# Second attention: maxima folded into the stacked operands, and stack loads by pairs

## The chip, the cores and the metric

The kernel runs on one core of a Trainium2 chip. The metric is the device time of one execution in microseconds. TensorE, VectorE, ScalarE, POOL (GpSimd) and SP have each their own instruction stream and are ordered only by semaphores. SP issues DMAs.

## The reference

Two transformer blocks over x of 8 x 256 tokens and 128 features: attention with 16 heads of 8 features that keeps the 27 largest scores of a row, a mixture of 16 experts with capacity 160, a second attention with rotated q and k, and an MLP. What the change touches is the second attention:

```python
q, k = _apply_rope(q, S), _apply_rope(k, S)          # (8, 16, 256, 8) each
attn = jnp.einsum('bhqd,bhkd->bhqk', q, k) / SCALE
attn = jax.nn.softmax(attn, axis=-1)
out = jnp.einsum('bhqk,bhkd->bhqd', attn, v)
```

## The kernel before, in words

**Operands.** A float32 product is made of bf16 products: q and k are each split into three bf16 parts of 8 rows (`part` on ScalarE, `leave` on POOL), written to DRAM (`parts_d`) and read back by SP as stacks of 72 rows (`STACK`): rows of q hold part a three times, rows of k hold all three parts three times, so one product over the stack sums all nine pairs of parts. The stacks live in `ring`, which the expert stage uses for weights. Slots for 8 iterations (`SLOTS1`) hold 4 head rows (`JH`) each of q, and 32 rows further on of k. Rows 64 to 127 are zeroed beforehand: by ScalarE ahead of the first attention, and by VectorE's `clear_slot` as each expert's slot comes free.

**Iterations.** The second attention has 32 iterations, one per batch and group of four heads. Its engines run a pipeline of steps. In step `it`, TensorE (`attention1`, `step`) makes in this order: `turned_scores` of iteration it-2 for heads 0 and 1; `scores1` of `it`, first half; `turn_peaks` of it-1; `turned_scores` for heads 2 and 3; `scores1`, second half; `sum_values` of it-3; `turn_back` of it-4. `scores1` are plain scores, from which VectorE's `max_half` takes the row maxima. POOL's `split_peaks` splits these into three bf16 parts, `turn_peaks` turns them into a 12x256 tile in PSUM, and ScalarE's `save_pkT` copies it to `pkT`. `turned_scores` are the transposed scores less the maxima: for each head one product of `sel` (12 rows of -1 and 0) with `pkT` (512 columns, L1010), and two of 256 columns with the stacks (L1013), all into one bank. ScalarE's `exps` read them. `sum_values` multiplies by the values that POOL's `stage_v` has staged. It shares a PSUM bank with the turned maxima and so waits for `pkT_saved`. ScalarE's `save_ot`, `turn_back`, and VectorE's `reciprocals` and `contexts` end an iteration.

**Loads.** SP's `load_batch` stores the six pieces of a batch's parts (L318), waits until they have landed, and issues four group loads (`load_stack`), each three DMAs for q (L330) and one for k (L333). A load waits until its slot is free (`st_done`), and until the load two before it has landed.

TensorE runs its steps 6 to 31 in a hardware loop of two steps, the other engines likewise.

Of the kernel before, what the change touches and what calls it, by code (L numbers as in the profile page):

```python
# [12 lines left out]
P = 128  # L13
# [33 lines left out]
PEAKS = PARTS * JH  # L47
UT = JH * KT
# [4 lines left out]
def build(nc, x, w0, bqk0, bv0, bo0, gate, w1, w2, w5, bqk1, bv1, bo1, ffw1, ffb1, ffw2, ffb2,  # L53
          ident_d, cos_d, sin_d, triu_d, rev_d, spill_d, sel_d, out):

    with ExitStack() as ctx:
# [78 lines left out]
        sel_f = e_sb[0:PEAKS, 0, 0:2, :].rearrange("p u n -> p (u n)").rearrange("p (j n) -> p j n", j=JH)  # L135
# [76 lines left out]
        stack_in = [pair("stack_in0"), pair("stack_in1")]  # L212
        stored = sem("stored")
# [27 lines left out]
        ps_pkT = ps[0:PEAKS, 6, SEQ:2 * SEQ]  # L241
        ps_ctx = ps[:, 7, 0:SEQ]
# [28 lines left out]
        SETUP = 9  # L271
        ROUTE, SLOT = 8, 8
        NORMS = {"qkv0": 0, "gates": 1, "qkv1": 2, "mlp": 3}
# [7 lines left out]
        def left_of(L, b):  # L281
            return left[L][:, :, tokens(b % 2)]

# [15 lines left out]
        def _(sp):  # L299
# [9 lines left out]
            for dst, src in ((bv_b[0][:], bv0.partition_broadcast(P)), (sel_f, sel_d), (bo_b[0][:], bo0.partition_broadcast(P))):  # L309
                sp.dma_start(dst, src).then_inc(consts_in, 16)  # L310
# [25 lines left out]

            def load_batch(L, b):

                for a in range(PARTS):
                    store_part(L, b, a)  # L340
                sp.wait_ge(parts_out[L], 16 * 2 * PARTS * (b + 1))
                for g in range(GROUPS):
                    load_stack(L, b * GROUPS + g)
# [54 lines left out]
        def _(pool):  # L398
# [120 lines left out]
            def serve1():  # L519
# [9 lines left out]
                step(0, 0)  # L529
                step(0, 1)  # L530
                for c in range(1, CHUNKS):
                    start = (c - 1) * ITERS // CHUNKS + 2
                    for n in range(2 * PARTS):
                        step((start + n) // 2, (start + n) % 2)
                        if n % PARTS < PARTS - 1:
                            leave(1, 2 * c + n // PARTS, n % PARTS)
                    for t in range(c - 1, CHUNKS if c == CHUNKS - 1 else c):
                        add_bias(2, t, bo_b[1])
                    with pool.Fori(start // 2 + PARTS, ITERS // 2 if c == CHUNKS - 1 else start // 2 + 4) as h:
                        step(h, 0)  # L540
                        step(h, 1)
# [13 lines left out]
            pool.wait_ge(consts_in, 16 * 3)  # L555
# [37 lines left out]
        def _(act):  # L593
# [59 lines left out]
            def save_pkT(L, h, p):  # L653
# [5 lines left out]
                nc.scalar.activation(pkT[0:PEAKS, p, :], ps_pkT, ACT.Copy).then_inc(pkT_saved[L], 1)  # L659
# [59 lines left out]
            def attention1():  # L719
# [11 lines left out]
                def last(it):  # L731
                    step(it // 2, it % 2)

                for it in range(2):
                    last(it)
                for c in range(1, CHUNKS):
                    start = (c - 1) * ITERS // CHUNKS + 2
                    for n in range(2 * PARTS):
                        last(start + n)
                        part(1, 2 * c + n // PARTS, n % PARTS)  # L740
                    with act.Fori(start // 2 + PARTS, ITERS // 2 if c == CHUNKS - 1 else start // 2 + 4) as h:
                        step(h, 0)
                        step(h, 1)
                for it in range(ITERS, ITERS + LAG):
                    last(it)
# [84 lines left out]
        def _(pe):  # L830
# [156 lines left out]
            def scores1(h, p, hp):  # L987

                it = 2 * h + p
                if hp == 0:  # L990
                    pe.wait_ge(stack_in[1][p], 16 * 4 * (h + 1))
# [3 lines left out]
                for jj in range(2):  # L995
                    q, k = stacked(h, p, 2 * hp + jj)
                    for qt in range(KT):
                        mm = nc.tensor.matmul(dst[:, 2 * jj + qt, :], q[:, qt * P:(qt + 1) * P], k, start=True, stop=True)  # L998
                mm.then_inc(scores_done[1], 1)

            def turned_scores(L, h, p, j):

                n = JH * (2 * h + p) + j
                if j == 0:
                    pe.wait_ge(pkT_saved[L], 2 * h + p + 1)
                if j >= 2 or since(h, p, 1):
                    pe.wait_ge(pt_done[L], n - 1)
                q, k = stacked(h, p, j)
                out = ps[:, 4 + j % 2, :]
                nc.tensor.matmul(out.rearrange("p (a n) -> p a n", a=KT), sel[:, j, :],  # L1010
                                 pkT[:, p, :].unsqueeze(1).to_broadcast([P, KT, SEQ]), start=True, stop=False, skip_group_check=True)
                for kt in range(KT):
                    mm = nc.tensor.matmul(out[:, kt * SEQ:(kt + 1) * SEQ], k[:, kt * P:(kt + 1) * P], q,  # L1013
                                          start=False, stop=(L == 1 and kt == KT - 1), skip_group_check=True)
# [8 lines left out]
            def turn_peaks(L, h, p):  # L1023
# [5 lines left out]
                if since(h, p, LAG + L):  # L1029
                    pe.wait_ge(ot_saved[L], it - LAG + 1 - L)  # L1030
                for qt in range(KT):
                    mm = nc.tensor.matmul(ps_pkT[:, qt * P:(qt + 1) * P], pk[:, p, :, :, qt].rearrange("p a j -> p (a j)"), ident_b[:],  # L1032
# [65 lines left out]
            def attention1():  # L1098
                def step(h, p):
# [16 lines left out]
                for it in range(6):  # L1116
                    step(it // 2, it % 2)
                with pe.Fori(3, ITERS // 2) as h:
                    step(h, 0)
                    step(h, 1)  # L1120
                step(ITERS // 2, 0)
                pe.wait_ge(pkT_saved[1], ITERS)
                for it in range(ITERS + 1, ITERS + LAG):
# [101 lines left out]
        def _(dve):  # L1225
# [439 lines left out]
```

## Time and profile before

| | |
|---|---|
| median of 3 runs | 927.92 us (925.80 to 929.47) |
| the profiled execution | 935.35 us, span 933.5 us |
| mean granted TensorE clock | 0.908 |
| busy over the span | PE 75%, DVE 76%, ACT 62%, POOL 46% |
| first attention | about 30 to 575 us |
| experts and routing | about 575 to 680 us |
| projections of the second attention | about 675 to 704 us |
| second attention | about 704 to 880 us |
| MLP | about 880 to 933 us |

PE is a matmul, PEld a weight load, DVE is VectorE, ACT is ScalarE, SPq the DMA issues of SP. L12 is line 12 of the kernel. Times of a trace count from the start of its span. The DMA share is the mean busy share of the core's 16 DMA engines.

### The profile page before, as it was taken

To read this page: it belongs to the slowest core of one execution; us is meant where nothing else is said; L and a number is where in the kernel's file an instruction comes from. 1 tells how busy PE (TensorE), PEld (TensorE's weight loads), DVE (VectorE), ACT (ScalarE), POOL (GpSimd) and SP (SyncE) were. 2 spreads that over 40 slices of the span, in tenths; PEclk is the share of its full clock that TensorE was granted. 3 is DMA by queue.
4 is the path that set the end of the run, shared out by engine and by line. 5 is a ranking of instruction groups with operands and counts; after the bars stand their busy time and mean duration, and the time that the engine had idled before them with its cause. 6 is when DMAs were issued, how large, how long until landed. Compare 5 with 4: busy or idle time off the path is not lost.

```text
span 933.5 us, 17798 instructions
## 1 busy us (share of the span) xinstructions
PE 698.3 (75%) x4889; PEld 404.7 (43%) x4936; DVE 706.4 (76%) x2398; ACT 576.7 (62%) x1693; POOL 432.6 (46%) x739
## 2 busy tenths in 40 slices
PE   6567778787677776877787765297365999998877
PEld 3233434344344444444344433297133544454545
DVE  6599999999999999999999993145475555555452
ACT  5577878888687887777877872022143656565521
POOL 3255646474564764636565366240755423241130
PEclk9798988989899998899988998599597999999989
DMA  2233010010000100100010101162102222221001
GB/s 77 74 122 101 22 41 17 18 39 14 27 30 19 38 26 26 31 17 24 21 50 24 41 29 58 39 201 66 45 29 75 75 74 74 73 86 58 1 12 34
DMA packets 46952, 44.96 MB, mean 48 GB/s; under 512 B 4748, under 2 KB 34444, under 8 KB 46872
## 3 DMA queue, kind: packets, MB, share of 16 engines
q1 hardware_dynamic: 44568, 37.74, 13.0%
q0 software_dynamic: 2304, 6.29, 2.3%
q8 instruction: 33, 0.54, 0.2%
q14 instruction: 47, 0.39, 0.1%
HBM read 33.01 MB, written 11.01 MB: 47 GB/s over the span
## 4 chain that ended last, share of the span: by engine, by line
DVE 39%; PE 21%; DMA 11%; ACT 8%; issue 8%; POOL 6%; SPq 6%; POOLq 0%; DVEq 0%; ACTq 0%
DVE rest L1290 8%; DVE top L1285 6%; DMA ring<-parts_d 6%; DVE top L1271 6%; DVE top L1278 6%; DVE top L1296 5%; ACT sign L669 5%; SPq L330 4%; DMA parts_d<-hT 2%; PE ps L1045 2%; PE ps L978 2%; PE ps L1169 2%; SPq L318 2%; PE ps L926 2%; POOL xn_all L572 2%
## 5 line engine op out<-in xcount | busy, mean ns | idle before, releaser
L431 POOL TENSOR_SCALAR drop<-s_sb,thr 128x256 bf16<-128x256 f32 x256 | 230.6, 920 | 164.6 <-DVE thr L1345 164.5
L669 ACT ACTIVATE sign<-s_sb,top 128x256 bf16<-128x256 f32 x512 | 253.3, 496 | 44.8 <-DVE top L1271 43.3
L978 PE MATMUL ps<-sign,far_b 128*128 128x512 bf16 x209 | 86.2, 412 | 87.3 <-DVE top L1296 69.3
L1353 DVE TENSOR_REDUCE row_max<-ps 128x4 f32<-128x1024 f32 x64 | 78.3, 1224 | 57.6 <-PE ps L998 55.8
L979 PE MATMUL ps<-ones_b,low_b 128*128 128x512 bf16 x256 | 104.1, 407 | 17.6 <-ACT sign L669 15.5
L1010 PE MATMUL ps<-pkT,sel 128*128 128x512 bf16 x256 | 102.2, 399 | 19.3 <-ACT pt_sb L650 11.3
L1271 DVE MAX8 top<-s_sb 128x8 f32<-128x256 f32 x256 | 95.5, 417 | 19.5 <-ACT s_sb L679 19.1
L1290 DVE MATCH_REPLACE8 rest<-top,ps 128x256 f32<-128x256 f32 x256 | 105.6, 420 | 0.0
L983 PE MATMUL ps<-ring 128*128 128x256 bf16 x512 | 104.9, 289 | 0.0
L1013 PE MATMUL ps<-ring 128*128 128x256 bf16 (+1 forms) x512 | 104.0, 286 | 0.0
L1296 DVE MAX8 top<-rest 128x8 f32<-128x256 f32 x256 | 99.3, 421 | 0.0
L1285 DVE MAX8 top<-ps 128x8 f32<-128x256 f32 x256 | 96.8, 422 | 3.1 <-PE ps L983 3.0
L1278 DVE MAX8 top<-ps 128x8 f32<-128x256 f32 x256 | 95.6, 417 | 1.9 <-PE ps L983 1.9
L669 ACT ACTIVATION_READ_ACCUMULATOR sign<-s_sb,top 128x1 f32 x512 | 95.6, 187 | 0.0
L978 PEld LDWEIGHTS ps<-sign,far_b 128*128 128x128 bf16 x256 | 26.1, 102 | 135.3 <-ACT sign L669 67.5
L983 PEld LDWEIGHTS ps<-ring 128*128 128x128 bf16 x512 | 52.8, 103 | 69.6 <-issue 15.9
L679 ACT ACTIVATE s_sb<-ps 128x512 f32<-128x512 f32 x128 | 73.7, 576 | 6.7 <-PE ps L968 5.3
L659 ACT ACTIVATE pkT<-ps 12x256 bf16<-12x256 f32 x64 | 23.7, 370 | 86.8 <-PE ps L1032 86.7
L650 ACT ACTIVATE pt_sb<-ps 128x512 f32<-128x512 f32 x128 | 71.9, 587 | 4.7 <-PE ps L1013 4.4
L439 POOL COPY v_st<-v_all 128x72 f32<-128x72 f32 (+1 forms) x64 | 16.1, 251 | 126.6 <-PE ps L1045 126.6
L650 ACT ACTIVATE e_sb<-ps 128x512 f32<-128x512 f32 x128 | 71.7, 586 | 4.9 <-PE ps L1019 3.4
L1013 PEld LDWEIGHTS ps<-ring 128*128 128x128 bf16 (+1 forms) x512 | 51.4, 100 | 37.7 <-issue 9.4
(160 smaller groups left out, 1276.4 us busy)
## 6 DMA issues: line engine op xcount, KB each, us to landing
ring<-parts_d SPq DMA_DIRECT2D x192, 48.0 KB
ring<-parts_d SPq DMA_DIRECT2D x64, 144.0 KB
parts_d<-hT SPq DMA_DIRECT2D x96, 64.0 KB, 2.5
ring<-in_w SPq DMA_DIRECT2D x16, 256.0 KB, 3.0
ring<-in_w POOLq DMA_DIRECT2D x16, 256.0 KB, 3.9
dispatched<-zero_rows SPq DMA_DIRECT2D x1, 1280.0 KB, 8.3
xg<-dispatched SPq DMA_DIRECT2D x4, 320.0 KB, 5.1
expert_out<-y_sb SPq DMA_DIRECT2D x16, 80.0 KB, 2.4
```

The costliest lines, as they stand in the source:

```text
L431: ins = nc.gpsimd.tensor_scalar(drop[:, j, qt, :], s_sb[:, p, u, :], thr[:, p, u:u + 1], None, ALU.is_lt)
L650: nc.scalar.activation(pt1[p][:, j].rearrange("p a n -> p (a n)"), ps[:, 4 + j % 2, :], ACT.Exp, scale=SCALE)\
L669: ins = nc.scalar.activation(sign[:, r, j % 2, qt, :], s_sb[:, p, u, :], ACT.Sign, scale=-1.0, bias=top[:, p, u, 8 * r + 7:8 * r + 8], acc ...
L978: nc.tensor.matmul(out, far_b[:], sign[:, r, j % 2].rearrange("p q n -> p (q n)"), start=True, stop=False, skip_group_check=True)
L979: nc.tensor.matmul(out.rearrange("p (a n) -> p a n", n=P), low_b[:], ones_b[:].unsqueeze(1).to_broadcast([P, JH, P]), start=False, stop=Fa ...
L983: mm = nc.tensor.matmul(out[:, qt * SEQ:(qt + 1) * SEQ], q[:, qt * P:(qt + 1) * P], k, start=False, stop=(qt == KT - 1), skip_group_check= ...
L1013: mm = nc.tensor.matmul(out[:, kt * SEQ:(kt + 1) * SEQ], k[:, kt * P:(kt + 1) * P], q, start=False, stop=(L == 1 and kt == KT - 1), skip_g ...
L1271: ins = nc.vector.max(top[:, p, u, 0:8], s_sb[:, p, u, :])
L1278: ins = nc.vector.max(top[:, p, KT * j + qt, 8:16], ps_rebuilt[0][:, qt * SEQ:(qt + 1) * SEQ])
L1285: nc.vector.max(top[:, p, KT * j + qt, 16:24], ps_rebuilt[1][:, qt * SEQ:(qt + 1) * SEQ]).then_inc(last_step[j], 1)
L1290: nc.vector.match_replace(rest[:, qt, :], top[:, p, KT * j + qt, 16:24], ps_rebuilt[1][:, qt * SEQ:(qt + 1) * SEQ], NEG)\
L1296: nc.vector.max(top[:, p, KT * j + qt, 24:32], rest[:, qt, :]).then_inc(last_done if qt else third_read, 1)
```

## The change

- The k stack gets, in rows 96 to 107, what `sel` held: VectorE's `clear_slot` copies it in place of a memset. `sel` itself gets these rows too, by one more DMA and one more cast at the start.
- The turned maxima are written into rows 96 to 107 of the q stack: ScalarE writes them for heads 0 and 1, then VectorE (`stack_peaks`) for heads 2 and 3. One product over 128 rows then gives score less maximum, and the product with `sel` is gone. `turned_scores` for head 2, the next `turn_peaks`, and `sum_values` wait for VectorE's copy.
- `scores1` must see zeros in these rows, so each load clears them by a fifth DMA.
- SP loads iterations 0 and 1 singly, then two at a time: five DMAs per pair in place of eight.
- The hardware loops of the second attention are written out on TensorE, VectorE, ScalarE and POOL.

```diff
+PEAK_ROWS = slice(96, 96 + PEAKS)
+        LOADS = [(0, 1), (1, 1)] + [(it, 2) for it in range(2, ITERS, 2)]
+        LOAD_DMAS = 5
+        def peak_rows(it, hp):
+            row = it % SLOTS1 * JH + hp * JH // 2
+            return stack[PEAK_ROWS, row:row + JH // 2, :]
...
+            def load_groups(n):
+                it, size = LOADS[n]
+                if it + size > SLOTS1:
+                    sp.wait_ge(st_done[1], JH * (it + size - SLOTS1))
+                if n >= 2:
+                    sp.wait_ge(stack_in[1][n % 2], 16 * LOAD_DMAS * (n // 2))
+                b, g = it // GROUPS, it % GROUPS
+                row, rows = it % SLOTS1 * JH, size * JH
+                ts = slice(g * JH * SEQ, (g + size) * JH * SEQ)
+                for a in range(PARTS):
+                    sp.dma_start(stack[a * STACK // PARTS:(a + 1) * STACK // PARTS, row:row + rows, :],
+                                 parts_d[b, 0, a, :, ts].unsqueeze(0).to_broadcast([PARTS, HD, rows * SEQ])).then_inc(stack_in[1][n % 2], 16)
+                sp.dma_start(stack[PEAK_ROWS, row:row + rows, :], zero_rows[0:PEAKS].bitcast(BF16).unsqueeze(1).to_broadcast([PEAKS, rows, SEQ]))\
+                    .then_inc(stack_in[1][n % 2], 16)
+                row += SLOTS1 * JH
+                sp.dma_start(stack[0:STACK, row:row + rows, :],
+                             parts_d[b, 1, :, :, ts].rearrange("a d n -> (a d) n").unsqueeze(0).to_broadcast([PARTS, PARTS * HD, rows * SEQ]))\
+                    .then_inc(stack_in[1][n % 2], 16)
...
@@ save_pkT @@
-                nc.scalar.activation(pkT[0:PEAKS, p, :], ps_pkT, ACT.Copy).then_inc(pkT_saved[L], 1)
+                if L:
+                    nc.scalar.activation(peak_rows(it, 0), ps_peaks.unsqueeze(1).to_broadcast([PEAKS, JH // 2, SEQ]), ACT.Copy).then_inc(pkT_saved[1], 1)
...
@@ scores1 @@
-                if hp == 0:
-                    pe.wait_ge(stack_in[1][p], 16 * 4 * (h + 1))
+                if hp == 0 and it in LOAD_OF:
+                    n = LOAD_OF[it]
+                    pe.wait_ge(stack_in[1][n % 2], 16 * LOAD_DMAS * (n // 2 + 1))
...
@@ turned_scores @@
+                if L and j == 2:
+                    pe.wait_ge(peaks_stacked, 2 * h + p + 1)
...
-                nc.tensor.matmul(out.rearrange("p (a n) -> p a n", a=KT), sel[:, j, :],
-                                 pkT[:, p, :].unsqueeze(1).to_broadcast([P, KT, SEQ]), start=True, stop=False, skip_group_check=True)
+                if L == 0:
+                    nc.tensor.matmul(out.rearrange("p (a n) -> p a n", a=KT), sel[:, j, :],
+                                     pkT[:, p, :].unsqueeze(1).to_broadcast([P, KT, SEQ]), start=True, stop=False, skip_group_check=True)
...
@@ TensorE, attention1 @@
                         if live(k[0]):
                             pe.wait_ge(pkT_saved[1], 2 * k[0] + k[1] + 1)
+                            pe.wait_ge(peaks_stacked, 2 * k[0] + k[1] + 1)
                         sum_values(1, *v)
...
@@ VectorE, attention1 @@
+                def stack_peaks(it):
+                    dve.wait_ge(peaks_T[1], it + 1)
+                    dve.wait_ge(pkT_saved[1], it + 1)
+                    nc.vector.tensor_copy(peak_rows(it, 1), ps_peaks.unsqueeze(1).to_broadcast([PEAKS, JH // 2, SEQ])).then_inc(peaks_stacked, 1)
                 def step(h, p):
                     max_half(h, p, 0)
+                    k, t = back(h, p, 1), back(h, p, LAG + 2)
+                    if live(k[0]):
+                        stack_peaks(2 * k[0] + k[1])
                     max_half(h, p, 1)
...
@@ clear_slot @@
-                for w in (w1_ring, w2_ring):
-                    nc.vector.memset(w[STACK // 32 * 32:P, e % RING], 0.0).then_inc(stack_zeroed[1], 1)
+                rows, row = slice(STACK // 32 * 32, P), (SLOTS1 + e % RING) * JH
+                nc.vector.memset(w1_ring[rows, e % RING], 0.0).then_inc(stack_zeroed[1], 1)
+                nc.vector.tensor_copy(stack[rows, row:row + JH, :].rearrange("p j (a n) -> p j a n", n=P),
+                                      sel[rows].unsqueeze(2).to_broadcast([P - rows.start, JH, SEQ // P, P])).then_inc(stack_zeroed[1], 1)
```

## Rows read from the trace of the kernel before

**Rows 1.** Chain of waits, second attention; start us, us, what.

```profile
844.56 6.31 DMA ring<-parts_d
...
851.27 0.79 PE ps L998 x4
```

**Rows 2.** Timeline of SP's DMA issues; start us, us, engine line op out<-in.

```profile
705.39 2.12 SPq L330 DMA_DIRECT2D ring<-parts_d  x3
...
708.29 3.77 SPq L318 DMA_DIRECT2D parts_d<-hT  x6
...
714.93 2.23 SPq L330 DMA_DIRECT2D ring<-parts_d  x3
...
842.29 2.23 SPq L330 DMA_DIRECT2D ring<-parts_d  x3
```

**Rows 3.** Windows: busy us of each engine, then PEclk, DMA share, GB/s.

```profile
766.00:772.00 6.00, 5.90 (x48) 3.11 (x46) 3.41 (x5) 3.24 (x8) 1.01 (x5) 1.00 0.20 73
774.00:776.00 2.00, 2.00 (x22) 1.07 (x14) 1.28 (x3) 0.93 (x3) 1.02 (x5) 1.00 0.53 163
778.00:780.00 2.00, 1.93 (x23) 0.99 (x22) 1.23 (x1) 0.42 (x1) 0.22 (x2) 1.00 0.00 0
780.00:784.00 4.00, 3.70 (x31) 2.02 (x32) 1.82 (x4) 3.21 (x7) 1.93 (x6) 1.00 0.15 54
```

**Rows 4.** Timeline of one late step of the second attention, without loads.

```profile
860.40 0.38 PE L1010 MATMUL ps<-pkT,sel 128*128 128x512 bf16 x1
...
861.26 0.77 PE L998 MATMUL ps<-ring 128*128 x4
...
862.07 0.27 PE L1032 MATMUL ps<-ident_b,pk 128*12 128x128 bf16 x2
...
863.35 0.80 PE L998 MATMUL ps<-ring 128*128 x4
864.18 1.07 PE L1045 MATMUL ps<-e_sb,v_st 128*32 128x256 f32 x16
...
865.46 0.38 PE L1010 MATMUL ps<-pkT,sel 128*128 128x512 bf16 x1
...
865.68 0.25 POOL L439 COPY v_st<-v_all 128x72 f32 x1 [3.83 <-PE ps L1045]
...
866.72 0.20 POOL L464 TENSOR_TENSOR pk<-pk_left,pk 128x8 bf16<-128x8 f32 x1
...
867.05 0.27 PE L1032 MATMUL ps<-ident_b,pk 128*12 128x128 bf16 x2
```

**Rows 5.** Groups, 710 to 880 us: count | busy us, mean ns | idle before.

```profile
L1353 DVE TENSOR_REDUCE row_max<-ps 128x4 f32<-128x1024 f32 x63 | 77.2, 1225 | 57.6 <-PE ps L998 55.8 <-POOL pk L464 1.7
L1010 PE MATMUL ps<-pkT,sel 128*128 128x512 bf16 x128 | 49.9, 390 | 0.8 <-ACT e_sb L650 0.6
...
L650 ACT ACTIVATE e_sb<-ps 128x512 f32<-128x512 f32 x64 | 34.9, 595 | 1.5 <-PE ps L1013 0.7
...
L659 ACT ACTIVATE pkT<-ps 12x256 bf16<-12x256 f32 x32 | 11.8, 367 | 21.0 <-PE ps L1032 21.0
```

**Rows 6.** Timeline: a VectorE read of PSUM, and score products outside the loop.

```profile
22.28 0.74 DVE L1256 TENSOR_SCALAR qk_all<-ps,bqk_sb 128x512 f32<-128x512 f32 x1
...
724.12 0.60 PE L998 MATMUL ps<-ring 128*128 128x256 bf16 x4
```

**Rows 7.** Timeline of VectorE, expert stage.

```profile
638.75 1.02 DVE L1558 MEMSET ring<- 64x512 f32 x2 [0.16 <-issue]
640.13 1.03 DVE L1565 TENSOR_SCALAR ehT<-ps 128x320 f32<-128x320 f32 x2 [0.35 <-PE ps L1169]
```

**Rows 8.** Windows of the first attention and one of the second, columns as in rows 3.

```profile
135.00:140.00 5.00, 3.03 (x12) 0.91 (x13) 5.00 (x22) 2.31 (x8) 1.95 (x3) 0.73 0.14 48
140.00:145.00 5.00, 4.98 (x24) 2.98 (x26) 3.75 (x13) 4.59 (x17) 5.00 (x6) 0.59 0.04 14
764.00:768.00 4.00, 2.71 (x18) 1.27 (x16) 1.45 (x2) 2.56 (x7) 1.71 (x4) 1.00 0.19 73
```

More of the change, by code:

```diff
@@ L47 @@
 PEAKS = PARTS * JH
+PEAK_ROWS = slice(96, 96 + PEAKS)
+SCORE_ROWS = P
 UT = JH * KT
@@ L270, in build @@
         PARTS_AT = {1 + n: piece for n, piece in enumerate(PIECES[2 * PARTS:])}
-        SETUP = 9
+        PARTS1_AT = {(c - 1) * ITERS // CHUNKS + 2 + n: (2 * c + n // PARTS, n % PARTS) for c in range(1, CHUNKS) for n in range(2 * PARTS)}
+        BIAS_AT = {8: 0, 16: 1, 24: 2, 25: 3}
+        SETUP = 10
         ROUTE, SLOT = 8, 8
+        LOADS = [(0, 1), (1, 1)] + [(it, 2) for it in range(2, ITERS, 2)]
+        LOAD_DMAS = 5
+        LOAD_OF = {it: n for n, (it, size) in enumerate(LOADS)}
         NORMS = {"qkv0": 0, "gates": 1, "qkv1": 2, "mlp": 3}
@@ L341, in load_batch @@
                 sp.wait_ge(parts_out[L], 16 * 2 * PARTS * (b + 1))
-                for g in range(GROUPS):
-                    load_stack(L, b * GROUPS + g)
+                if L:
+                    for n in range(len(LOADS)):
+                        if LOADS[n][0] // GROUPS == b:
+                            load_groups(n)
+                else:
+                    for g in range(GROUPS):
+                        load_stack(0, b * GROUPS + g)
             sp.wait_ge(stack_zeroed[0], 2)
@@ L527, in step @@
                     split_peaks(1, h, p)
[L529 to L541, printed above, removed]
+                for it in range(ITERS):
+                    step(it // 2, it % 2)
+                    if it in PARTS1_AT and PARTS1_AT[it][1] < PARTS - 1:
+                        leave(1, *PARTS1_AT[it])
+                    if it in BIAS_AT:
+                        add_bias(2, BIAS_AT[it], bo_b[1])
                 for it in range(ITERS - LAG, ITERS):
@@ L729, in step @@
                         save_ot(1, 2 * v[0] + v[1])
-                def last(it):
+                for it in range(ITERS + LAG):
                     step(it // 2, it % 2)
[L734 to L745, printed above, removed]
+                    if it in PARTS1_AT:
+                        part(1, *PARTS1_AT[it])
                 save_rowsT("out1", 0)
@@ L1114, in step @@
                         turn_back(1, 2 * t[0] + t[1])
-                for it in range(6):
+                for it in range(ITERS + 1):
                     step(it // 2, it % 2)
[L1118 to L1121, printed above, removed]
                 pe.wait_ge(pkT_saved[1], ITERS)
+                pe.wait_ge(peaks_stacked, ITERS)
                 for it in range(ITERS + 1, ITERS + LAG):
@@ L1438, in step @@
                         contexts(1, 2 * t[0] + t[1])
-                for it in range(6):
+                for it in range(ITERS):
                     step(it // 2, it % 2)
-                with dve.Fori(3, ITERS // 2) as h:
-                    step(h, 0)
-                    step(h, 1)
+                stack_peaks(ITERS - 1)
                 for it in range(ITERS - LAG - 2, ITERS - 2):
@@ L1524, in _ @@
             dve.wait_ge(setup_dve, 5)
-            nc.vector.tensor_copy(sel[0:PEAKS], sel_f).then_inc(setup_dve, 1)
+            for rows in (slice(0, PEAKS), PEAK_ROWS):
+                nc.vector.tensor_copy(sel[rows], sel_f[rows]).then_inc(setup_dve, 1)
             nc.vector.tensor_copy(ident_b[:], ident[:]).then_inc(setup_dve, 1)
```

22 lines of the change are left out of this document (14 added, 8 removed).

## Prediction

> **What bounds the kernel now.** I read the chain of waits over the second attention first. Late in it the chain consists of load after load: the last piece of a batch's first stack load lands, and the score products of step 28 start at that moment [rows 1]. (A step is one group of four heads of one batch; step 28 is the first of batch 7.) So the loads come with no lead at all, and the next view to read is SP's queue.
>
> SP works batch by batch: six stores of the split q and k, a wait until they have landed, four group loads of four DMAs each. The third and the fourth load wait besides until the load two before has landed. The loads of batch 1 are issued at 714.93, those of batch 7 at 842.29 [rows 2]: six cycles in 127.4 us, 21.2 us each. I then ask whether that is issue or transfer. With loads alone in flight the DMA share is 0.20 at 73 GB/s [rows 3], 3.2 of 16 engines, and I take it that three engines are full and thirteen idle. With stores it is 0.53 at 163 GB/s, for 2.0 us after their landing 0.00, and in the next four 0.15 at 54 GB/s, because small DMAs come one by one. A batch's loads are 4 x 288 KiB = 1.18 MB, at 73 GB/s 16.2 us of the 21.2. So the waits of SP between loads hide under full engines. That is transfer, not issue.
>
> Last, the step itself where no load is late: from 860.40 to 865.46, 5.06 us, with TensorE nearly always busy [rows 4]. Four steps are 20.2 us (20.0 at 5.0, which I use below), just under the 21.2 us of the loads. Two limits lie within 5% of each other, and a gain on TensorE alone is worth no more than the DMA lets through.
>
> **The change part by part.**
>
> *The selector products go.* 128 of them are removed, which the groups show at 390 ns each [rows 5], but those ends overlap with what follows: in the step two selector products and their four score products, started from 860.40 on, make way for L998 at 861.26 [rows 4], 0.86 us for 2,048 columns of which half are the selector's. One costs 0.22 us, four of them 0.87 us a step. Written out, the step also loses register work: four score products take 0.60 us in the part that is written out already [rows 6] and 0.77 to 0.80 us in the loop [rows 4]. TensorE's own work falls from about 5.0 to 3.9 us.
>
> *The hand-over of the maxima grows.* Before, sum_values of a step waited for ScalarE's 12x256 copy, 367 ns [rows 5]. Now ScalarE copies 12x512 and VectorE, after it, another 12x512. Neither operation is in this trace. ScalarE's 128x512 takes 595 ns [rows 5]; I bound its copy between 0.37 and 0.60 us and take 0.6. For VectorE the nearest row reading PSUM is 128x512 in 0.74 us [rows 6]; bounds 0.4 and 0.75, I take 0.7. In VectorE's order the copy stands between the two maxima, 1.23 us each [rows 5], and queued behind it are the second maximum and the reciprocals and contexts. TensorE's sum_values waits for it, behind that ot_saved and POOL's v_st, and behind v_st POOL's split of the maxima. Followed round from the end of the first four score products: turning the peaks waits for POOL some 0.45 us and takes 0.3 [rows 4], ScalarE's copy 0.7 with its signal, so VectorE may start at 1.5 (its maximum ends at 1.35, so it isn't the limit); its copy 0.7, signal 0.15, sum_values 1.0 [rows 4], turn_back and four turned products and four score products 1.4. That is 4.8 us. POOL's branch closes in it as well: v_st 0.43 after sum_values, then its operations until 866.92 [rows 4]. So a step free of DMA falls from 5.0 only to 4.8 (4.5 if both copies are at their low ends, 5.1 if signals cost twice this), four steps 19.2 us. The gain on TensorE is mostly eaten by the hand-over, and what is late next is VectorE's copy.
>
> *Loads by pairs.* The bytes are the same. Five DMAs per pair in place of eight, the last new one clearing 12 rows. The source's outermost dimension is still the three parts, and I keep three full engines. Pieces grow from 2 to 4 KiB. Stores move pieces of 512 B at 163 / (0.53 x 16) = 19.2 GB/s an engine, 27 ns a piece; loads pieces of 2 KiB at 73 / (0.20 x 16) = 22.8, 90 ns [rows 3]. A line through both gives 6 ns fixed and 175 ns for 4 KiB: loads of a batch take 15.7 us instead of 16.2 (bounds: 16.2 if size is worth nothing, 15.0 if the 0.7 us left over below goes with the number of DMAs). The clearing rows are 16 pieces of 512 B per batch and engine, 0.4 us (0 to 1.5). Cycle now: 16.2 loads, 1.3 stores (48 pieces of 27 ns an engine), 2.0 empty after the landing [rows 3], 1.0 at the thin start (four us at 54 instead of 73 GB/s), which leaves 0.7 unassigned. Cycle after: 15.7 + 1.3 + 2.0 + 0.4 + 0.7, the thin start gone since DMAs are twice as large: 20.1 us. Six cycles: 6 x (21.2 - 20.1) = **-6.6 us**. SP's stores of the next batch are issued sooner, but on the three engines their pieces stand behind the pair's, so they land no sooner: nothing is taken for it. The waits on stack slots ask for an iteration one later, finished some three steps before the pair is due: nothing, and about 2 us per batch if the kernel ran with less lead.
>
> The Trainium skill, page "DMA: Bandwidth & Descriptors", section "Why a DMA increments its semaphore by 16 and not by 1", says that a DMA runs on the largest number of engines up to 16 that divides the slowest dimension of both sides. With 72 or 24 rows on one side and 3 parts on the other that is three, before and after. By that rule the pairs win no engine. The trace agrees, at a share of 0.20.
>
> *Pair granularity.* Step 28 can start only when two groups have landed: issue to first data 1.5, two groups 7.7, landing and the clearing rows 0.8: 10.0 us after the issue, against 842.29 to 851.27, 9.0, now [rows 1, 2]: **+1.0 us**, once, since every batch keeps the same lag. *Start:* batch 0's last loads are issued earlier than at 705.39 [rows 2], as only one load still waits for another; stores of batch 1, at 708.29 now [rows 2], land up to 1.5 us earlier: 0 to -1.5, I take **-1.0**. *Last four steps*, when nothing loads any more: 4 x -0.2 = **-0.8**. *Drain:* eight selector products less against one new hand-over of 0.7 with little beside it: **-0.5** (-1.5 to +1).
>
> *Expert stage.* Eight slots have one memset of 0.51 us (two in 1.02) [rows 7] replaced by a 1,024-element bf16 copy, bounded by 0.3 and 1.2 us. An expert's turn there has about 0.35 us of VectorE to spare [rows 7], so six of them cost at worst 6 x 0.4; **+0.5**, range -0.5 to +2.5. The setup's extra DMA and 12x512 cast lie before a normalize that waits for POOL: nothing, 0.8 us without that cover. First attention: its selector rows 96 to 107 meet zero rows of pkT, same instructions: nothing. Programs written out on four engines: the first attention is so already, and its trace shows no stall for it: nothing, at worst a few us.
>
> Sum: -6.6 + 1.0 - 1.0 - 0.8 - 0.5 + 0.5 = **-7.4 us**. The profiled execution of 935.35 would take 927.95; it stood 7.4 above the median, so the median goes from 927.9 to **920.5 us**.
>
> **The rivals.** *A, the loads stop being the limit* (4 KiB pieces or fewer DMAs are worth more than the line says, or part of the 2.0 empty us goes): then the step of 4.8 sets the pace, 6 x (21.2 - 19.2) = -12, with the small terms -13, at 4.5 a step -20: 915 to 908. For it: 0.7 us of the cycle that I can't assign. Against: the engines' share is flat at 0.20.
>
> *B, the cycle stays.* The same bytes on the same engines, clearing rows at their high end, no gain per piece: 6 x 0 plus small terms, -4 to +2: 924 to 930. For it: share and GB/s; against: the thin start is visible and goes.
>
> *C, slower, by TensorE's clock.* The selector products kept TensorE dense. The second attention held a granted clock of 1.00 even in a stretch with 2.71 of 4 us busy [rows 8]. In the first attention, where TensorE waits more, it is 0.73 in a stretch with 3.03 of 5 us busy and 0.59 in the next, that is part of the time at 1.2 GHz [rows 8]. After the change TensorE works 3.9 of 5.0 us. A step at 1.2 GHz would need about 6.5 us, 1.5 more than the loads allow. It decides from some eight of 32 steps at half clock, a mean of 0.85 over the stage: then -7.4 + 8 x 1.5 is a loss of 4.6; with 16 steps 927.9 + 16 = 944.5.
>
> *D, the hand-over is longer* than 5.3 us a step, from where it replaces the loads as the limit; at 5.6 it costs 29 x 0.3 = 9, less the small terms: 935. Against: it needs 0.8 us more than the rows add up to.
>
> **How the numbers follow.** Forecast 0.50, A 0.15, B 0.18, C 0.12, D 0.05. A measurement of this kernel can tell about 0.5%, 4.6 us. The forecast's own range, 916 to 925, lies nearly all beyond it: 0.45 faster and 0.05 same. With A that is 0.60 faster, with B 0.23 within 0.5%, C and D 0.17 slower. The range reaches from A's fast half, 908, into C and D, 933.
>
> **What would show it.** Between the first loads of batch 1 and of batch 7, SP's queue should take 120 us, not 127; if 127, B; if under 116, A. The share with loads alone should stay at 0.20 with 75 to 77 GB/s. In the last steps the period should be 4.8 us, with sum_values waiting for VectorE's copy of 0.7 us; 5.3 or more is D. A granted clock under 0.9 between 720 and 870 is C. The prediction is wrong at its root if loads run on more engines, or if steps are short of data although SP's cycle has shrunk.

## The result, and the profile after

The changed kernel takes 922.73 us (median of 20 runs, 919.64 to 927.38), the kernel before 929.11 (20 runs, 923.3 to 934.34). The ratio is 0.9944 with a 95% interval of 0.9924 to 0.9963, that is 3.4 to 7.1 us less. The forecast was 920.5, with 908 to 933 around it. The profiled execution took 926.19 us, its span is 924.4.

First SP's queue, the rows that answer to [rows 2]. Columns are start, duration, then what was issued and, in brackets, what ended the idle time before.

```profile
715.42 2.23 SPq L361 DMA_DIRECT2D ring<-parts_d  x3
...
723.17 9.25 SPq L331 DMA_DIRECT2D parts_d<-hT  x6
735.00 2.23 SPq L361 DMA_DIRECT2D ring<-parts_d  x3
...
742.83 4.37 SPq L331 DMA_DIRECT2D parts_d<-hT  x6
...
834.46 2.23 SPq L361 DMA_DIRECT2D ring<-parts_d  x3
```

From the first load of batch 1 to that of batch 7 it is now 119.0 us, not 127.4, 19.8 a batch. The six stores of every other batch take 9 to 10 us to issue. What SP waits for, between 700 and 880 us (total, times, longest), is new too:

```profile
SPq L361 <- DMA parts_d<-hT: 35.0, 7, 7.5
SPq L331 <- ACT hT L654: 20.2, 9, 5.9
```

Before, the same view had 16.7 us for the landing of stores and 0.4 us for ScalarE's copies of the parts. The chain of waits shows both in one turn of two batches (start, duration, what):

```profile
785.95 0.63 ACT hT L654
786.60 0.60 SPq L331
787.24 8.16 DMA parts_d<-hT
795.42 0.73 SPq L361
...
798.58 7.51 DMA ring<-parts_d
806.14 0.61 PE ps L1022 x4
```

A store lands 8.2 us after its issue, with the loads of the pair issued just before it still in flight (with wider loads, in an experiment below, SP's longest wait for a landing falls to 1.4 us); then the loads take 3.2 us to issue and 7.5 to land. The engines' share with loads alone (columns as in [rows 3]) is that of before, at slightly more GB/s:

```profile
730.00:732.00 2.00, 1.52 (x14) 0.97 (x12) 1.28 (x3) 1.67 (x4) 0.95 (x5) 1.00 0.19 80
750.00:752.00 2.00, 1.87 (x17) 1.20 (x15) 1.56 (x3) 1.94 (x4) 1.76 (x5) 1.00 0.19 78
...
704.00:870.00 166.00, 122.89 (x1130) 69.53 (x1130) 116.91 (x157) 105.84 (x208) 56.65 (x179) 0.94 0.23 76
```

The last line is the stage: a granted clock of 0.94, where before it was 0.96 from 704 to 880. From 720 to 860 alone it is 0.99, and 1.00 before. TensorE is busy 122.9 of 166 us, before it was 158.7 of 176.

The late step, which answers to [rows 4], on TensorE, with VectorE's maximum and the two copies, and the groups of the copies (count | busy us, mean ns | idle before):

```profile
852.70 1.07 PE L1074 MATMUL ps<-pt_sb,v_st 128*32 128x256 f32 x16 [0.63 <-issue]
...
854.41 0.60 PE L1022 MATMUL ps<-ring 128*128 128x256 bf16 x4
855.05 1.22 DVE L1380 TENSOR_REDUCE row_max<-ps 128x4 f32<-128x1024 f32 x1 [0.41 <-PE ps L1022]
855.14 0.28 PE L1061 MATMUL ps<-ident_b,pk 128*12 128x128 bf16 x2
...
855.35 0.70 PE L1040 MATMUL ps<-ring 128*128 128x256 bf16 x4
855.62 0.59 ACT L691 ACTIVATE ring<-ps 12x512 bf16<-12x512 f32 x1
...
855.88 0.60 PE L1022 MATMUL ps<-ring 128*128 128x256 bf16 x4
...
856.31 0.70 DVE L1462 CAST ring<-ps 12x512 bf16<-12x512 f32 x1
...
857.11 1.07 PE L1074 MATMUL ps<-e_sb,v_st 128*32 128x256 f32 x16 [0.63 <-issue]
```

```profile
L1462 DVE CAST ring<-ps 12x512 bf16<-12x512 f32 x32 | 22.3, 697 | 12.2 <-ACT ring L691 11.6
...
L691 ACT ACTIVATE ring<-ps 12x512 bf16<-12x512 f32 x32 | 18.9, 589 | 17.0 <-PE ps L1061 16.3
...
L654 ACT ACTIVATE hT<-s_sb 128x512 bf16<-128x512 f32 x12 | 7.5, 622 | 0.0
```

This step takes 4.41 us. Where ScalarE also makes a part (0.62 us), the period is 4.92 to 4.93, as from 813.77 to 818.70. In both, sum_values stands idle for 0.63 us, until VectorE's copy (here 851.90 to 852.60, in the next step 856.31 to 857.01) has ended. In this step that copy starts as VectorE's own maximum ends (856.27), with ScalarE's copy done shortly before (856.21).

**Where the 7.5 us of the stage went.** The first product of the output projection (L870 before, L893 after) starts at 871.77 us in the trace after and at 879.23 before, from equal starts of the stage. Cut at the loads of batch 1 and 7 and at the score products of step 28 (851.27 before, 845.59 after), the difference is +0.5, -8.3, +2.15 and -1.8. The profiled executions differ by 9.2; the other 1.7 us lie behind, in the last stage, where both kernels do the same work at different granted clocks (0.88 from 890 to 933 us before, 0.92 from 880 to 924 after).

### The profile page after: what moved, and what is told of

It reads as the page before. It is cut to its first block, busy times and chain, and to the rows that moved or that the text cites. A ratio compares the mean times of both kernels' runs of the same rounds, so it can differ in the third digit from the quotient of the medians.

```text
span 924.4 us, 16545 instructions
## 1 busy us (share of the span) xinstructions
PE 665.3 (72%) x4761; PEld 391.3 (42%) x4808; DVE 727.2 (79%) x2431; ACT 583.0 (63%) x1693; POOL 431.9 (47%) x739
## 4 chain that ended last, share of the span: by engine, by line
DVE 40%; PE 22%; issue 10%; DMA 10%; ACT 10%; POOL 5%; SPq 3%; DVEq 0%; ACTq 0%; POOLq 0%
DVE rest L1317 8%; DVE top L1312 7%; DVE top L1298 6%; DVE top L1305 6%; DVE top L1323 5%; ACT sign L703 5%; DMA ring<-parts_d 5%; DMA parts_d<-hT 4%; PE ps L1074 3%; PE ps L1196 2%; PE ps L1001 2%; PE ps L1205 2%; PE ps L1040 2%; POOL xn_all L603 2%; PE ps L949 2%
## 5 line engine op out<-in xcount | busy, mean ns | idle before, releaser
L1006 PE MATMUL ps<-ring 128*128 128x256 bf16 x512 | 104.3, 288 | 0.0
L1040 PE MATMUL ps<-ring 128*128 128x256 bf16 x512 | 96.5, 287 | 5.4 <-ACT e_sb L681 3.5
L1006 PEld LDWEIGHTS ps<-ring 128*128 128x128 bf16 x512 | 52.7, 103 | 69.8 <-issue 16.0
L477 POOL COPY v_st<-v_all 128x72 f32<-128x72 f32 x64 | 16.1, 251 | 118.9 <-PE ps L1074 118.9
L1037 PE MATMUL ps<-pkT,sel 128*128 128x512 bf16 x128 | 51.9, 405 | 18.9 <-ACT pt_sb L681 11.3
L1046 PE MATMUL ps<-neg_b,drop 128*128 128x128 bf16 x512 | 53.9, 232 | 13.8 <-POOL drop L469 13.2
L1040 PEld LDWEIGHTS ps<-ring 128*128 128x128 bf16 x512 | 46.9, 101 | 36.9 <-issue 12.0
```

Of the source, the lines that this page charges most:

```text
L1006: mm = nc.tensor.matmul(out[:, qt * SEQ:(qt + 1) * SEQ], q[:, qt * P:(qt + 1) * P], k, start=False, stop=(qt == KT - 1), skip_group_check= ...
```

## The experiments

The theory after the result was this: the loads' three engines are still the limit, the pairs are the whole gain, and removing the selector products gives nothing. Its rivals: the writing out or TensorE's lighter work made the gain; the hand-over cost what TensorE had won; or ScalarE's late copies now hold the stores. "Six cycles" below is SP's time between the first loads of batches 1 and 7, "31 periods" the time from the first sum_values to the last (before 127.4 and 158.3 us, changed kernel 119.0 and 150.4). Times are medians, ratios are to the kernel before on the same chip (927.61, 926.87 and 928.84 us for the three groups of four).

**Only written out.**

```diff
@@ TensorE, attention1; VectorE, ScalarE and POOL likewise @@
-                for it in range(6):
+                for it in range(ITERS + 1):
                     step(it // 2, it % 2)
-                with pe.Fori(3, ITERS // 2) as h:
-                    step(h, 0)
-                    step(h, 1)
-                step(ITERS // 2, 0)
...
```

> The kernel before with only the four hardware loops of the second attention written out. Theory (the cycle of a batch's loads sets the pace): SP's six cycles between the first loads of batch 1 and of batch 7 stay at 127 us, and only the last four steps gain, 0.3 us each: 1 to 2 us faster than before. Rival (TensorE's step sets the pace): 29 steps lose 0.3 us of register work each, about 8 us faster.

Measured: 928.47 us, ratio 0.9985 (0.9951 to 1.002); six cycles 125.2, 31 periods 156.7. But the steps between loads fell from 4.57 to 5.12 us, most of them over 4.84, to 4.29 us, 4.44 with a part, though all selector products are still there. The writing out makes the step some 0.6 us shorter, and the loads take nearly all of it back: six cycles are 2.2 us shorter in the trace, and the time shows no gain.

**Written out, and loads by pairs** (four DMAs a pair, selector products kept, no clearing, no hand-over).

```diff
+        LOADS = [(0, 1), (1, 1)] + [(it, 2) for it in range(2, ITERS, 2)]
...
+                if hp == 0 and it in LOAD_OF:
+                    n = LOAD_OF[it]
+                    pe.wait_ge(stack_in[1][n % 2], 16 * 4 * (n // 2 + 1))
```

> The run above plus the loads by pairs, with four DMAs each as there are no rows to clear; selector products and the old hand-over are kept. Theory: the six cycles fall to about 6 x 19.7 = 118 us, the step of 4.7 us is under that, and the kernel is 7 to 9 us faster than before, as fast as the whole change or faster. Rival (the removed selector products bring the gain): no faster than the run above.

Measured: 918.84 us, ratio 0.9887 (0.9832 to 0.9942); six cycles 116.8, 31 periods 147.5. The pairs alone bring 8.5 us of cycle against the kernel only written out (125.2). The rest of the change takes nothing off: with it the six cycles are 119.0 and the 31 periods 150.4. That it adds time is not shown, since the intervals of the two ratios overlap.

```profile
808.43 2.23 SPq L352 DMA_DIRECT2D ring<-parts_d  x3
...
814.40 5.86 SPq L322 DMA_DIRECT2D parts_d<-hT  x6
827.58 2.23 SPq L352 DMA_DIRECT2D ring<-parts_d  x3
```

**Selector products alone removed** from the kernel before; the maxima are then not subtracted, and the scale of the exponentials is smaller so that they stay finite.

```diff
-                nc.tensor.matmul(out.rearrange("p (a n) -> p a n", a=KT), sel[:, j, :],
...
+                if L == 0:
+                    nc.tensor.matmul(out.rearrange("p (a n) -> p a n", a=KT), sel[:, j, :],
...
```

> The kernel before without the 128 selector products of the second attention (the maxima are left out, and the exponentials of the second attention take a 64th of the scores so that they stay finite); loops, loads and all copies as before. Theory: the six cycles stay at 127 us, the late steps without loads fall from 5.0 to about 4.4 us: 2 to 4 us faster than before. Rival (TensorE's work sets the pace): 0.87 us a step, 20 us faster or more.

Measured: 928.73 us, ratio 0.9983 (0.9952 to 1.0013); six cycles 127.2. No gain is seen from 128 products fewer, and one over 4.5 us is excluded. Even in the last steps, free of loads, the periods are 4.86 to 4.97 us against 4.86 to 5.06: TensorE then waits for GpSimd's split of the maxima instead.

```profile
863.06 0.60 PE L998 MATMUL ps<-ring 128*128 x4
864.23 0.27 PE L1033 MATMUL ps<-ident_b,pk 128*12 128x128 bf16 x2 [0.56 <-POOL pk L464]
864.57 0.91 PE L1014 MATMUL ps<-ring 128*128 x4
```

**The change with single loads.**

```diff
-        LOADS = [(0, 1), (1, 1)] + [(it, 2) for it in range(2, ITERS, 2)]
+        LOADS = [(it, 1) for it in range(ITERS)]
```

> The changed kernel with every load for one iteration (five DMAs each, the clearing one included), all else as changed. Theory: the cycle returns to 21.6 to 22 us, six of them to 130 to 132, and the kernel is 10 to 13 us slower than the changed one, 3 to 7 slower than before. Rival (pairs don't matter, TensorE's work does): as fast as the changed kernel.

Measured: 935.58 us, ratio 1.0091 (1.0057 to 1.0125); six cycles 134.5. Without the pairs the change loses 8 us. Against the kernel only written out (125.2) that is 1.55 us a batch, for four clearing DMAs, the hand-over and the selector products that are gone.

**The parts copied early,** one after each step from step 1.

```diff
-        PARTS1_AT = {(c - 1) * ITERS // CHUNKS + 2 + n: (2 * c + n // PARTS, n % PARTS) for c in range(1, CHUNKS) for n in range(2 * PARTS)}
+        PARTS1_AT = {1 + n: (2 + n // PARTS, n % PARTS) for n in range(6 * PARTS)}
```

> The changed kernel with ScalarE's copies of the second attention's query and key parts put one after each step from the second step on (18 steps in a row), in place of six after each eighth step's start; nothing else. In the changed kernel SP's stores (L331) wait 20.9 us for the copies (ACT hT, L654) and SP's loads 36.5 us for the stores to land. Theory (the pace of 19.84 us a batch is a loop: loads land, four steps, copies, stores, their landing, loads): with the copies made early the stores go out as soon as SP reaches them, the waits on ACT hT fall under 3 us, the cycle falls to 18 to 19 us and the time by 4 to 10 us against the changed kernel (913 to 919). Rival (three DMA engines at full load alone are the pace, waits of SP only show it): the waits on ACT hT go, the cycle stays within 0.3 us of 19.8 and the time within 2 us. Second rival: the copies in every early step make each step 4.9 us in place of 4.4 and the loads collide with stores: slower by up to 3 us.

Measured: 922.42 us, ratio 0.9951 (0.992 to 0.9981); six cycles 119.3. SP's waits (columns as above):

```profile
SPq L361 <- DMA parts_d<-hT: 50.9, 7, 7.7
SPq L331 <- ACT hT L654: 1.2, 3, 0.7
```

The wait for the copies is gone and that for the landing has grown by nearly as much (35.0 to 50.9). My theory of a loop through ScalarE falls: issued sooner, the stores only wait longer to land.

**Wider loads in the changed kernel.** The order of the parts in device memory is changed, so that a DMA's source has 24 or 8 rows outermost, not the repeat by 3. (The copies repeat every row of the source three times; the kernel before puts that repeat outermost, and it is now put second.) The first attention's loads are changed too.

```diff
-        parts_d = nc.dram_tensor("parts_d", (BATCH, 2, PARTS, HD, HEADS * SEQ), BF16, kind="Internal").ap()
+        parts_d = nc.dram_tensor("parts_d", (BATCH, 2, HD, PARTS, HEADS * SEQ), BF16, kind="Internal").ap()
...
+                sp.dma_start(stack[0:STACK, row:row + rows, :],
+                             parts_d[b, 0, :, :, ts].rearrange("d a n -> (d a) n").unsqueeze(1).to_broadcast([HD * PARTS, PARTS, rows * SEQ])).then_inc(stack_in[1][n % 2], 16)
...
+                    sp.dma_start(stack[a:STACK:PARTS, krow:krow + rows, :],
+                                 parts_d[b, 1, :, a, ts].unsqueeze(1).to_broadcast([HD, PARTS, rows * SEQ])).then_inc(stack_in[1][n % 2], 16)
```

> The changed kernel with the parts stored in another order in device memory, so that the query rows of a load are one DMA over 24 rows, each read three times, and the key rows three DMAs of 8 rows, each read three times; both attentions; the same bytes, four in place of four DMAs and the clearing one. In the changed kernel the loads alone hold a DMA share of 0.18 to 0.20 of 16 engines at 76 to 80 GB/s, three engines. Theory (three engines carry the loads and their time sets the cycle): the share with loads alone rises above 0.4, a pair lands in under 4 us, the steps of 4.92 and 4.41 us (24 of each kind by 18 and the rest) set the pace, six cycles fall from 119.0 to 112 to 115 us and the first attention's start loses 2 to 4 us too: 912 to 918 against 922.7. Rival (the loop of steps, copies and stores sets it, the loads' width does not matter): six cycles stay within 1.5 us of 119, time within 2 us of the changed kernel.

Measured: 912.17 us, ratio 0.9823 (0.9782 to 0.9864); 31 periods 144.4. (The first sum_values stands at 718.21 against 722.66, but that is no gain of this stage: its first store, too, is issued 4.8 us earlier in this trace, at 681.11 against 685.89, and with early copies and narrow loads the first sum_values stood at 718.93.) The same bytes run at twice the rate (batch 1's loads, in which TensorE still has a granted clock of 0.50):

```profile
706.00:708.00 2.00, 1.22 (x6) 0.53 (x6) 0.70 (x1) 0.43 (x1) 0.57 (x3) 0.50 0.46 158
708.00:710.00 2.00, 1.91 (x9) 1.03 (x8) 1.71 (x2) 1.25 (x3) 0.00 (x0) 0.50 0.47 149
710.00:712.00 2.00, 0.72 (x5) 0.35 (x5) 1.36 (x2) 0.20 (x1) 0.99 (x5) 0.50 0.58 175
```

TensorE waits for no load any more. Its longest total wait is sum_values behind VectorE's copy (PE between 720 and 860; waits for ScalarE's exponentials follow with 6.3 us):

```profile
PE ps L1072 <- issue: 17.6, 28, 0.6
```

**Wider loads in the kernel before** (the same edit; hardware loops, single loads and selector products kept).

```diff
+                             parts_d[b, 0, :, :, ts].rearrange("d a n -> (d a) n").unsqueeze(1).to_broadcast([HD * PARTS, PARTS, JH * SEQ])).then_inc(stack_in[L][it % 2], 16)
```

> The kernel before with the same order of the parts in device memory and the same wider loads, one step at a time, both attentions; hardware loops, selector products and all else as before. Theory (three DMA engines are the limit of 21.2 us a batch): six cycles fall from 127.4 to 120 to 123 us, four steps of TensorE's 5.0 us, and the time by 6 to 12 us to 916 to 922. Rival (the transfers' latency from issue to landing, not their width): six cycles over 125 us, gain under 3 us. If it gives as much as the whole change did, the change's pairs were one way to relieve the same queue.

Measured: 915.72 us, ratio 0.9864 (0.982 to 0.9908); six cycles 115.9, 31 periods 149.1. One layout gives about twice what the whole change gave. The steps of the loop, 4.57 to 5.18 us each, are now the pace. The wide loads of the first attention may have a share in the time: the second attention's first store is issued at 678.5 to 681.4 us in the five traces with wide loads, and at 681.6 to 686.0 in all with narrow ones.

**The maxima in another bank.** They are turned into the free half of the bank of the contexts; turn_back, not sum_values, waits for the copies.

```diff
-        ps_peaks = ps[PEAK_ROWS, 6, SEQ:2 * SEQ]
+        ps_peaks = ps[PEAK_ROWS, 7, SEQ:2 * SEQ]
...
+                        sum_values(1, *v)
+                    if live(t[0]):
                         if live(k[0]):
                             pe.wait_ge(pkT_saved[1], 2 * k[0] + k[1] + 1)
                             pe.wait_ge(peaks_stacked, 2 * k[0] + k[1] + 1)
-                        sum_values(1, *v)
-                    if live(t[0]):
```

> The changed kernel with the turned maxima written to the free half of the bank in which contexts are turned back, in place of the bank of the value sums; so sum_values (L1074) no longer waits for ScalarE's and VectorE's copies of the maxima, turn_back does. In the changed kernel sum_values starts right after VectorE's copy, 0.63 to 0.91 us idle, in every step: 4.41 us where ScalarE makes no part, 4.92 where it does. Theory (the hand-over of the maxima is the step's limit where loads are not): steps of the last batches fall to 3.8 to 4.1 us, the last six steps and the steps between loads give 2 to 5 us in all: 918 to 921. Rival (VectorE's chain of two maxima, copy and contexts or the wait for loads takes over at once): steps fall by under 0.15 us and the time by under 1.5 us.

Measured: 920.28 us, ratio 0.9918 (0.9888 to 0.9949); six cycles 119.4, 31 periods 148.4. Steps between loads fell to between 4.2 and 4.6 us, the cycle did not: the loads again. A gain of some 2 us against the changed kernel lies within the intervals, and is not shown by itself.

**Wider loads and early copies,** both edits above in the changed kernel.

```diff
+        parts_d = nc.dram_tensor("parts_d", (BATCH, 2, HD, PARTS, HEADS * SEQ), BF16, kind="Internal").ap()
...
+        PARTS1_AT = {1 + n: (2 + n // PARTS, n % PARTS) for n in range(6 * PARTS)}
```

> The changed kernel with the wider loads and with ScalarE's copies of the parts one after each step from the second on (both earlier edits together). With the wider loads alone 31 periods of sum_values took 144.4 us, 18 steps of 4.93 and 10 of 4.41 and no wait for loads between them, although SP's stores waited 37.2 us for the copies. Theory (the steps alone set the pace once the loads are wide): SP's waits on the copies go, the 31 periods stay at 143 to 146 us and the time within 2 us of 912.2. Rival (the late stores still cost, through loads that land late): the periods fall below 142 and the time by over 3 us.

Measured: 911.2 us, ratio 0.9813 (0.9792 to 0.9834); 31 periods 143.7, 15 of 4.93 and 13 of 4.41 among them. The steps alone set the pace.

**The same with the selector products,** no hand-over, no clearing: the kernel of pairs alone with both edits.

```diff
+        parts_d = nc.dram_tensor("parts_d", (BATCH, 2, HD, PARTS, HEADS * SEQ), BF16, kind="Internal").ap()
...
+        PARTS1_AT = {1 + n: (2 + n // PARTS, n % PARTS) for n in range(6 * PARTS)}
```

> The kernel before, written out and with loads by pairs (the selector products kept, no hand-over of the maxima, no clearing), with the wider loads and the early copies. Its steps between loads took 4.44 us with a copy of a part and 4.29 us without one in the kernel of pairs alone, against 4.93 and 4.41 with the hand-over. Theory (the hand-over costs more than the selector products that it replaces): 31 periods of 18 x 4.44 + 10 x 4.29 + 11.3 = 134 us, 10 us less than with the hand-over and wide loads, 900 to 904. Rival (with TensorE busy in nearly all of the step its granted clock falls, or the loads bind again at the shorter step): periods over 140 us, 908 to 914.

Measured: 900.9 us, ratio 0.9711 (0.9688 to 0.9734); 31 periods 133.6. Where the loads don't limit, the kernel that keeps the selector products is 10.3 us faster than the one above (911.2), which has the hand-over and the clearing. TensorE is busy 119.3 of the 120 us from 720 to 840, at a granted clock of 1.00:

```profile
828.82 0.38 PE L1018 MATMUL ps<-pkT,sel 128*128 128x512 bf16 x1
829.03 0.38 PE L1021 MATMUL ps<-ring 128*128 128x256 bf16 x2
...
831.84 1.07 PE L1053 MATMUL ps<-e_sb,v_st 128*32 128x256 f32 x16
832.84 0.44 PE L1063 MATMUL ps<-ident,ot_sb 128*128 128x128 f32 x2
833.11 0.38 PE L1018 MATMUL ps<-pkT,sel 128*128 128x512 bf16 x1
```

**All of it:** the change, wider loads, early copies, the other bank.

```diff
+        parts_d = nc.dram_tensor("parts_d", (BATCH, 2, HD, PARTS, HEADS * SEQ), BF16, kind="Internal").ap()
...
+        ps_peaks = ps[PEAK_ROWS, 7, SEQ:2 * SEQ]
...
+        PARTS1_AT = {1 + n: (2 + n // PARTS, n % PARTS) for n in range(6 * PARTS)}
```

> The changed kernel with wider loads, early copies and the turned maxima in the bank of the contexts, so that sum_values does not wait for the copies of the maxima. With that bank alone the steps between loads took 4.2 to 4.55 us, where each waits for the chain maximum, GpSimd's four operations, turn, ScalarE's copy, VectorE's copy, maximum. Theory: 31 periods of 18 x 4.35 + 10 x 4.2 + 11 = 131 to 136 us, 9 to 13 us less than with the hand-over as it is, 900 to 905, about as good as the kernel that keeps the selector products: the hand-over's place, not the idea, costs the change. Rival (the loads bind first or VectorE's copy delays the maxima of the next half): periods over 139, 907 to 912.

Measured: 898.16 us, ratio 0.9666 (0.9644 to 0.9689), the fastest; 31 periods 129.7. Moving one 12-row tile to another bank is worth 13 us once the loads are wide (911.2 to 898.16). Against the kernel that keeps the selector products (900.9) the whole is 2.7 us ahead, and the two intervals just touch. No run moves the tile in a kernel that keeps the selector products, so what folding the maxima into the stacks is worth by itself stays open. Sum_values no longer waits; what is late now is the turn of the maxima, for GpSimd:

```profile
832.48 0.28 PE L1061 MATMUL ps<-ident_b,pk 128*12 128x128 bf16 x2 [0.69 <-POOL pk L500]
...
833.14 0.60 PE L1020 MATMUL ps<-ring 128*128 128x256 bf16 x4
833.67 1.07 PE L1074 MATMUL ps<-e_sb,v_st 128*32 128x256 f32 x16
```

**Pairs and the clearing DMA,** without the hand-over.

```diff
+                sp.dma_start(stack[96:96 + PEAKS, row:row + rows, :], zero_rows[0:PEAKS].bitcast(BF16).unsqueeze(1).to_broadcast([PEAKS, rows, SEQ]))\
+                    .then_inc(stack_in[1][n % 2], 16)
```

> The kernel before, written out and with loads by pairs, and the changed kernel's fifth DMA of a load added, which writes zeros to twelve rows of the query stack (here rows that are zero already); selector products kept, no hand-over. The kernel without that DMA took 918.84 us and six cycles of 116.8, the changed kernel 922.7 and 119.0. Theory (the hand-over's longer steps are what the change loses against pairs alone, the clearing is worth its own 0.4 us of three engines a batch, 2.5 us in six cycles at most): six cycles of 117 to 118.5 us, time 919 to 921. Rival (the clearing costs nothing, it goes to other engines than those of the loads): 116.8 and no change. Second rival (the clearing is the whole loss: SP's issue of 0.85 us and the piece in the queue ahead of the keys): 119 us and over, 922 to 923.

Measured: 921.65 us, ratio 0.9915 (0.9882 to 0.9949); six cycles 119.7. The clearing costs 2.9 us in six cycles, 0.49 a batch, and that is more than all by which the changed kernel's cycle (119.0) stands above that of pairs alone (116.8). The other two traces with narrow pairs and the clearing agree, with 119.3 and 119.4. The second rival is the nearest, though in time the intervals of the two ratios overlap.

```profile
796.40 0.85 SPq L354 DMA_DIRECT2D ring<-zero_rows  x1
```

Whether it is SP's issue of 0.85 us, twice a batch, or the pieces on the engines stays open; no run separates them.

## Why the prediction was right or wrong

**What bounds it: right.** A share of 0.19 to 0.20, three of 16 engines, carried the loads before and after. One reading was off: the source's outermost dimension is not the three parts but the repeat by three, which is the same number, and so the remedy of putting it second was not seen. By the rule of the Trainium skill, page "DMA: Bandwidth & Descriptors", section "Why a DMA increments its semaphore by 16 and not by 1", a 3 outermost gives three engines, and 24 and 8 rows against 72 and 24 give 12 and 8. The runs with wider loads had a share of 0.46 to 0.58 at 149 to 175 GB/s, a mean of 7 to 9 engines busy. The traces agree with three before, and with a number between the two, gaps between the DMAs included, after.

**Loads by pairs: right in kind, -6.6 forecast, -8.3 measured for the whole change.** Pairs alone gave -8.5 (125.2 to 116.8), 1.4 a batch, where the text had 1.5 (0.5 for larger pieces, 1.0 for the thin start). The clearing, put at 0.4 a batch, measured 0.49. A term put at nothing was the writing out: it took 2.2 us of cycle in one trace (127.4 to 125.2), though nothing is seen in the median.

**The selector products: the removal worth nothing, for a reason that was half seen.** The text put the late step down to TensorE's work, 5.0 us with 0.87 of selectors, because TensorE was nearly always busy in it. That step failed. Written out, the step with selectors is 4.29 us; without them in the loop it is still 4.86 to 4.97. So the loops cost some 0.6 us of the 5.0, where I had taken only 0.2 from the score products, and behind TensorE stood GpSimd's split. The four engines' loops were written out together, so no run says whose loop cost it.

**The hand-over: a flat 4.8 us forecast, 4.41 and 4.92 measured.** The copies were sized right, 0.589 and 0.697 us against 0.6 and 0.7, and VectorE's copy is what sum_values waits for, as forecast. The branch summed to 4.8 was too long by 0.4: in the late step above the turn starts 0.13 us after the score products (855.01), not 0.45, and VectorE's copy 1.30 after them, not 1.5, as soon as its own maximum has ended, which the text had said is not the limit; the way back from sum_values to the next score products is shorter by 0.1. ScalarE's copy of a part, 0.62 us in 18 of the 32 steps, was left out of the sum and puts 0.5 back, and then VectorE does wait for ScalarE. The statement that TensorE's gain is "mostly eaten" was too kind: against the selectors written out (4.29 and 4.44) the hand-over makes every step longer, by 0.12 and by 0.48. With narrow loads this is hidden. With wide ones the 31 periods differ by 10.1 us (143.7 and 133.6), of which these longer steps make nearly all: 15 x 0.49 and 13 x 0.12 are 8.9.

**Pair granularity and the start: mis-sized.** Step 28 started 11.13 us after the issue, not 10.0: +2.15 in place of +1.0. The start gave +0.5 in place of -1.0. The start did not gain in the trace of pairs alone either: from the stage's first store to batch 1's first load it took 29.0 us before, 29.1 with pairs alone and 29.5 in the changed kernel. Here "they land no sooner" was right, and more so than meant: in the turn shown above a store lands 8.2 us after its issue. That SP would wait 20 us for ScalarE's parts was not foreseen; it cost nothing, as the early copies show. The last steps and the drain gave -1.8, forecast -1.3. The errors of these terms (+2.2 in all) and those of the cycle (-1.7) and the expert stage (-0.5) cancel. That the stage's 7.5 us met the forecast's 7.4 is luck, while the cycle as the limit is not.

**Expert stage: +0.5 forecast, none seen.** The copy that replaces a memset is the faster of the two, 0.365 against 0.485 us; VectorE is busy 22.0 us from 600 to 650.

**The rivals.** A (loads stop being the limit) and B (cycle stays) are excluded by 119.0 us of cycle, C, whose sign was a clock under 0.9 from 720 to 870, by 0.99 from 720 to 860, D by steps under 5.0. C was not baseless: from 768 to 772 us, after a stretch with waits, the changed kernel's clock was 0.72. The hand-over is indeed a cost, but under cover of the loads.

## What to carry to other kernels

A queue whose share stays flat at three sixteenths is a layout question first: look at the outermost dimension of the source, a repeat included, before regrouping the transfers. Don't put a price on work removed from an engine that is nearly always busy before you know what else ends at the same moment; here three edits (loop, selectors, loads) each hid behind the next, and the order in which they were tried decides what each seems to be worth. And a hand-over through a shared bank is priced by who must wait for the bank, not by its copies.

## What the runs showed of the hardware

A copy of 12 rows took nearly as long as an operation of as many columns on 128: 589 ns for 12x512 on ScalarE, where 128x512 takes 595, and 697 on VectorE, where the 128x512 read of PSUM took 740 [rows 6]. Four score products that follow each other in 0.60 us when written out take 0.79 in the hardware loop, and the whole step 4.86 to 5.06 us in place of 4.29.

TensorE's granted clock in the second attention was not set by its mean load. From 720 to 840 us it was 1.00 with 119.3 of 120 us busy and 0.99 with 100.0, both with wide loads. But with narrow loads and no selector products in the kernel before it was 0.94 with 99.9 busy. There TensorE waited 3.34 us for a load, the clock fell from 2.4 to 1.2 GHz (a granted clock of 0.50 from 744 to 748 us), and sum_values took 1.94 us in place of 1.07. Columns are as in [rows 3], then lines of TensorE's timeline:

```profile
740.00:760.00 20.00, 15.92 (x117) 7.90 (x117) 9.86 (x13) 10.07 (x23) 5.33 (x17) 0.83 0.23 77
760.00:780.00 20.00, 16.81 (x142) 8.65 (x141) 11.32 (x16) 12.23 (x27) 6.99 (x23) 1.00 0.23 75
```

```profile
742.68 1.03 PE L998 MATMUL ps<-ring 128*128 x4 [3.34 <-DMA ring<-parts_d]
...
745.78 1.94 PE L1046 MATMUL ps<-e_sb,v_st 128*32 128x256 f32 x16
...
751.22 1.07 PE L1046 MATMUL ps<-pt_sb,v_st 128*32 128x256 f32 x16
```

Whether such a stretch costs time of its own while the loads set the pace, no run separates.
